# Making the destination's part of the last layer's messages one stage earlier

### Which function is being tuned?

```python
m = x @ W
ew = edge_attr[:, 3:4]
ea = edge_attr[:, :3] @ We + be
xi = ew * m[dst]
xj = ew * m[src]
ea = ew * ea
h = jnp.concatenate([xi, xj, ea], axis=-1) @ Wpre + bpre
...
s1 = jax.ops.segment_sum(h, dst, num_segments=n_nodes)
...
out = jnp.concatenate([m, out], axis=-1) @ Wpost + bpost
gi = out @ Wih + bih
gh = x @ Whh + bhh
...
return (1.0 - z) * n + z * x
```

### Which lines change?

The product of the destination's row and of the attributes with their weights is made for each pair in the second spreading stage, copied from PSUM into XD and stored to a DRAM tensor `own_d`. In the last stage, `raw` is one matmul per half: the lower rows of its weights are as before, the upper ones are the identity, and ENDS takes the stored product in place of the row of HH. The two turning banks of the spreading stage become one, so that the other is free for the product. In the last stage's ScalarE program the eviction of the total is put ahead of the squared mean.

```diff
+        own_d = dram("own_d", (NPAIR * P, HALF))
...
-                        nc.vector.tensor_copy(bd["ends"][q, c], PS[1][0:D, (128, 64)[h]:(192, 128)[h]]).then_inc(b, 1)
+                        nc.vector.tensor_copy(bd["ends"][q, c], i64 if h else PS[1][0:D, 128:192]).then_inc(b, 1)
+                    nc.vector.tensor_copy(bd["wd"][q, q], PS[1][0:D, 64:128]).then_inc(b, 1)
...
+        AT = [big[4 + j][0:36, 0:512] for j in range(4)]
...
+            TURNED = [PS[0], PS[0] if products else PS[1]]
+            APART = 1 if products else 2
...
+                    if products:
+                        for t in AT:
+                            nc.gpsimd.memset(t, 0.0).then_inc(sem(name + " attributes cleared"), 1)
...
+                    def attributes(i, j):
+                        down = i * -1 + (NPAIR - 1)
+                        for h in range(2):
+                            sp.dma_start(AT[j][32 * h:32 * h + 4, :], comp_d[:, bass.ds(down * PAIR + h * HALF, HALF)]).then_inc(sem(f"{name} attributes landed {j}"), 16)
+
+                    def store(i):
+                        down = i * -1 + (NPAIR - 1)
+                        sp.wait_ge(sem(name + " product kept"), i + 1)
+                        sp.sem_inc(sem(name + " sp turn"), 1)
+                        sp.dma_start(own_rows(down), XD[:, bass.ds(down * 512, 512)]).then_inc(sem(name + " product written"), 16)
...
+                        if products and began(i - 1):
+                            store(i - 1)
+                            if exists(i + 3):
+                                sp.sem_inc(sem(name + " sp turn"), 1)
+                                attributes(i + 3, (j + 3) % 4)
...
+                    def keep_product(i):
+                        down = i * -1 + (NPAIR - 1)
+                        act.wait_ge(sem(name + " product"), i + 1)
+                        nc.scalar.activation(XD[:, bass.ds(down * 512, 512)], PS[1][:], ACT.Copy).then_inc(sem(name + " product kept"), 1)
...
                         if exists(i + 2):
                             rstd(i + 2, k)
+                        if products and began(i - 1):
+                            keep_product(i - 1)
...
-                        if not (isinstance(i, int) and i < 2):
-                            pe.wait_ge(sem(name + " y"), i - 1)
+                        if not (isinstance(i, int) and i < APART):
+                            pe.wait_ge(sem(name + " y"), i + 1 - APART)
...
+                    def product(i, m, j):
+                        down = i * -1 + (NPAIR - 1)
+                        pe.wait_ge(sem(name + " kept"), i + 1)
+                        if not (isinstance(i, int) and i == 0):
+                            pe.wait_ge(sem(name + " product kept"), i)
+                        nc.tensor.matmul(PS[1][:], bd["wd"][:], HH[:, bass.ds(down * 512, 512)], start=True, stop=False)
+                        pe.wait_ge(sem(f"{name} attributes landed {j}"), 32 * m + 32)
+                        nc.tensor.matmul(PS[1][:], attw[:], AT[j], start=False, stop=True).then_inc(sem(name + " product"), 1)
...
                         if exists(i + 4):
                             turn(i + 4, n + 2, k)
+                        if products and began(i - 1):
+                            product(i - 1, m if j else m - 1, (j + 3) % 4)
                         if exists(i + 3):
                             centre(i + 3, 1 - k, 4 + (j + 3) % 4)
...
-        spread("s3")
+        spread("s3", products=True)
...
-                        sp.dma_start(AT[h], comp_d[:, bass.ds(i * PAIR + h * HALF, HALF)]).then_inc(sem("l3 attr landed"), 16)
-                        sp.dma_start(ENDS[h][D:P, :], HH[h * D:(h + 1) * D, bass.ds(i * 512, 512)]).then_inc(sem("l3 hd landed"), 16)
+                        sp.dma_start(ENDS[h][D:P, :], own_rows(i)[h * D:(h + 1) * D, :]).then_inc(sem("l3 own product landed"), 16)
...
                 def body(i, r, k):
+                    act.wait_ge(sem("l3 total"), i + 1)
+                    nc.scalar.activation(OT, PS[3][:], ACT.Identity, bias=col(C_POST)).then_inc(sem("l3 out"), 1)
                     if exists(i + 1):
                         mean_squared(i + 1, 1 - k)
-                    act.wait_ge(sem("l3 total"), i + 1)
-                    nc.scalar.activation(OT, PS[3][:], ACT.Identity, bias=col(C_POST)).then_inc(sem("l3 out"), 1)
...
-                    pe.wait_ge(sem("l3 attr landed"), 32 * i + 32)
...
-                    for h in range(2):
-                        nc.tensor.matmul(PS[1 + h][:], attw[:], AT[h], start=True, stop=False)
-                    pe.wait_ge(sem("l3 hd landed"), 32 * i + 32)
+                    pe.wait_ge(sem("l3 own product landed"), 32 * i + 32)
                     for h in range(2):
                         pe.wait_ge(sem("l3 hs"), 2 * i + h + 1)
-                        nc.tensor.matmul(PS[1 + h][:], bd["ends"][:], ENDS[h], start=False, stop=True).then_inc(sem("l3 raw"), 1)
+                        nc.tensor.matmul(PS[1 + h][:], bd["ends"][:], ENDS[h], start=True, stop=True).then_inc(sem("l3 raw"), 1)
```

More of the change, by code:

```diff
@@ L159, in gnn_kernel @@
             "sumA", "sumB", "ends", "mmA", "mmB", "xxA", "xxB", "mq", "xq", "u0",
-            "z", "r", "in", "hz", "hr", "hn")}
+            "z", "r", "in", "hz", "hr", "hn", "wd")}
         BEFORE = sb("BEFORE", [P, 8 * P])
@@ L164, in gnn_kernel @@
             bd[name] = BEFORE[:, n * P:(n + 1) * P]
-        attw = sb("attw", [4, P])
+        attw = sb("attw", [36, P])
         sel = sb("sel", [P, 2])
@@ L654, in _ @@
                 for t in ("sumA", "sumB", "wews", "wa", "mmA", "mmB", "xxA", "xxB", "u0",
-                          "dz", "dr", "din"):
+                          "dz", "dr", "din", "wd"):
                     nc.gpsimd.memset(bd[t][:], 0.0).then_inc(sem("products cleared"), 1)
                 nc.gpsimd.memset(sel[:], 0.0).then_inc(sem("products cleared"), 1)
+                nc.gpsimd.memset(attw[:], 0.0).then_inc(sem("products cleared"), 1)
                 pool.wait_ge(sem("order set"), 1)
@@ L803, in _ @@
                 nc.vector.tensor_copy(t_w3p, PS[1][0:D, 64:256]).then_inc(f, 1)
-                dve.wait_ge(sem("products cleared"), 13)
+                dve.wait_ge(sem("products cleared"), 15)
                 for h in range(2):
@@ L817, in _ @@
                     nc.vector.tensor_copy(bd["wa"][q, q], t_wa[q, 0:1].broadcast_to([D, D])).then_inc(b, 1)
-                nc.vector.tensor_copy(attw[:], PS[1][0:4, 256:384]).then_inc(b, 1)
+                    nc.vector.tensor_copy(attw[32 * h:32 * h + 4, q], PS[1][0:4, 256:320]).then_inc(b, 1)
                 nc.vector.tensor_copy(bd["mmA"][:, 0:D], o_mm).then_inc(b, 1)
@@ L825, in _ @@
                 nc.vector.tensor_tensor(col(C_ATT), PS[1][:, 384:385], t_bias[:, 0:1], ALU.add).then_inc(b, 1)
-                dve.wait_ge(b, 4 + 16 + 8)
+                dve.wait_ge(b, 4 + 20 + 7)
                 nc.vector.tensor_tensor(col(C_ATT), col(C_ATT), t_bias[:, 1:2], ALU.add).then_inc(b, 1)
@@ L841, in _ @@
                 nc.vector.tensor_tensor(t_co[:], PS[4][0:D, 0:1], t_post_col[:], ALU.add).then_inc(f, 1)
-                dve.wait_ge(b, 4 + 16 + 8 + 10)
+                dve.wait_ge(b, 4 + 20 + 7 + 10)
                 for h in range(2):
@@ L846, in _ @@
                     nc.vector.tensor_tensor(t_big[7][0:D, 128 + 192 * h:192 + 192 * h], t_gin[:, 0:64], t_whh[:, 0:64], ALU.add).then_inc(b, 1)
-                    dve.wait_ge(b, 38 + 5 * h + 2)
+                    dve.wait_ge(b, 41 + 5 * h + 2)
                     nc.vector.tensor_copy(bd["dz"][q, q], t_big[7][0:D, 64 + 192 * h:128 + 192 * h]).then_inc(b, 1)
@@ L1429, in gnn_kernel, with own_rows, spread @@
         LS, RUNS = ([big[n][:, j * 256:(j + 1) * 256].bitcast(BF16) for j in range(4)] for n in (2, 3))
-        def spread(name, make_z=False):
+        AT = [big[4 + j][0:36, 0:512] for j in range(4)]
+        def own_rows(i):
+            return own_d.rearrange("(a f) c -> f a c", f=P)[:, bass.ds(i, 1), :].rearrange("f a c -> f (a c)")
+        def spread(name, make_z=False, products=False):
+            TURNED = [PS[0], PS[0] if products else PS[1]]
+            APART = 1 if products else 2
             stage_over()
@@ L1484, in _ @@
                         flags(i, i)
+                    if products:
+                        sp.wait_ge(sem(name + " attributes cleared"), 4)
+                        for i in range(4):
+                            attributes(i, i)
                     for i in range(2, 5):
@@ L1501, in body @@
                             flags(i + 4, j)
+                        if products and began(i - 1):
[3 more added lines that the diff above has]
+                                attributes(i + 3, (j + 3) % 4)
                     quads(sp, body, first=4, peel=4)
+                    if products:
+                        store(NPAIR - 1)
+                        sp.wait_ge(sem(name + " product written"), 16 * NPAIR)
```

(15 more changed lines are left out.)

### Where does the old version spend its time?

One profiled execution on the slowest core, in us unless ns is written; L12 is line 12 of the kernel. 1 busy time (PEld: TensorE's weight loads), 2 busy tenths in 40 slices (PEclk: granted clock), 3 DMA queues, 4 the chain that ended last, 5 costly groups with the idle time before them and its releaser, 6 DMA issues. The chain is left out here.

```text
span 2756.5 us, 27204 instructions
## 1 busy us (share of the span) xinstructions
PE 1891.9 (69%) x5928; PEld 935.8 (34%) x5928; DVE 1912.6 (69%) x3542; ACT 1050.2 (38%) x1723; POOL 1564.0 (57%) x1463
## 2 busy tenths in 40 slices
PE   2459999996666645435553236477777688888885
PEld 1324444443444422212221113233443233333332
DVE  6948777875888846645554758777776677777773
ACT  0000000000211124425452007588886466666663
POOL 3667666774555536657772213266663155578864
PEclk9969999998777767757776558799999799999998
DMA  2124444442222113311111433222221444444441
GB/s 71 27 77 127 117 132 132 123 127 71 49 48 48 44 51 106 114 42 25 25 26 32 129 124 118 68 77 78 82 84 61 122 125 129 129 134 135 134 133 40
DMA packets 154298, 242.29 MB, mean 88 GB/s; under 512 B 45017, under 2 KB 72900, under 8 KB 153381
## 3 DMA queue, kind: packets, MB, share of 16 engines
q1 hardware_dynamic: 111870, 203.58, 24.0%
q0 software_dynamic: 38400, 37.35, 7.2%
q10 hardware_dynamic: 3958, 0.63, 0.1%
HBM read 183.38 MB, written 66.71 MB: 91 GB/s over the span
## 5 line engine op out<-in xcount | busy, mean ns | idle before, releaser
L1148 POOL DMA_INDIRECT G<-ta,ST x400 | 393.3, 983 | 220.6 <-issue 113.4
L1033 PE MATMUL ps<-big,W0S 128*128 128x512 f32 x800 | 353.6, 595 | 7.5 <-DVE big L1073 7.5
L2227 POOL DMA_INDIRECT out_dram<-XG,SCT x200 | 229.9, 1149 | 141.1 <-issue 139.9
L890 ACT ACTIVATE SQ<-XC 128x512 f32<-128x512 f32 x150 | 94.1, 627 | 523.6 <-DVE XC L885 516.5
L970 POOL DMA_INDIRECT G<-in_x_dram,ST x200 | 198.8, 994 | 88.5 <-issue 64.8
L72 ACT ACT_TABLE_LOAD x80 | 102.6, 1283 | 319.9 <-PEq L68 315.5
L1033 PEld LDWEIGHTS ps<-big,W0S 128*128 128x128 f32 x800 | 149.1, 191 | 177.5 <-issue 169.6
L2220 POOL DMA_INDIRECT XD<-tb,ST x120 | 147.1, 1226 | 97.2 <-ACT ST L1142 62.7
L919 DVE TENSOR_TENSOR_SCAN S<-FL,CR,ps 64x512 f32<-64x512 bf16 x100 | 127.7, 1277 | 91.9 <-PE ps L1056 90.0
L1153 PE MATMUL ps<-ident,H 128*128 128x128 f32 x300 | 58.3, 327 | 186.3 <-DVE H L906 186.3
L978 POOL DMA_INDIRECT XG<-in_x_dram,ST x136 | 137.8, 1013 | 76.4 <-issue 46.4
(11 more groups left out here) (446 smaller groups left out, 4801.5 us busy)
## 6 DMA issues: line engine op xcount, KB each, us to landing
ta<-XD SPq DMA_DIRECT2D x50, 256.0 KB
Y<-XD SPq DMA_DIRECT2D x50, 256.0 KB, 2.4
W0S<-ew_d SPq DMA_DIRECT2D x25, 512.0 KB
TY<-rcnt_d SPq DMA_DIRECT2D x25, 512.0 KB
ta<-in_x_dram SPq DMA_DIRECT2D x25, 500.0 KB, 5.6
tb<-in_x_dram SPq DMA_DIRECT2D x25, 500.0 KB, 6.3
G<-in_x_dram SPq DMA_DIRECT2D x50, 224.0 KB
out_dram<-XG SPq DMA_DIRECT2D x50, 224.0 KB
```

What stands on the lines that cost most here:

```text
L1033: ins = nc.tensor.matmul(PS[2 + 2 * h + m][:], W0S[:, g, 2 * m:2 * m + 2, :].rearrange("p l o -> p (l o)"), MASKED[h][g], start=(g == 0), ...
L1148: nc.gpsimd.indirect_dma_start(G[k][:, c, :], None, table, bass.IndirectOffsetOnAxis(ap=ST[k][:, 0, c:c + 1], axis=0)).then_inc(sem(f"{nam ...
L2227: nc.gpsimd.indirect_dma_start(out, bass.IndirectOffsetOnAxis(ap=SCT[:, k, c:c + 1], axis=0), ROW[k][:, c, :], None, bounds_check=N - 1, o ...
```

### How long did it take before?

| What | Value |
|---|---|
| device time, median of 3 runs | 2758.41 us (2755.76 to 2762.0) |
| time of the profiled execution | 2758.42 us |
| span of the profiled execution | 2756.5 us |
| TensorE busy | 1891.9 us (69%) |
| VectorE busy | 1912.6 us (69%) |
| ScalarE busy | 1050.2 us (38%) |
| GpSimd busy | 1564.0 us (57%) |
| 1670 to 1765 us (second spreading): busy TensorE, VectorE, ScalarE | 53.97, 81.76, 61.77 of 95 us, granted clock 0.82 |
| 2300 to 2700 us (last layer): busy TensorE, VectorE, ScalarE | 357.72, 301.03, 254.03 of 400 us, granted clock 0.98 |

### Did it help?

Slower: a run takes 4.5% more time than it did.

| | Before | Changed |
|---|---|---|
| device time, median of 4 runs | 2757.67 us | 2878.95 us (2873.1 to 2894.37) |
| ratio, 95% interval | 1 | 1.045 (1.0434 to 1.0465) |
| time and span of the profiled execution | 2758.42, 2756.5 us | 2894.37, 2892.7 us |

The change costs 121 us. The profiled execution is the slowest of the changed kernel's four, so the trace shows 136 us.

A forecast was written before the change was run, and what follows sets the result against it. The last stage was taken as bound by a VectorE and ScalarE chain, the second spreading stage by a new TensorE-ScalarE loop. +43 us for its turns, about +5 for its ends and 3 back made +45: 2803 us, 2783 to 2828 (8 in 10).

The forecast's parts named there:

- The step that failed: the clock: Second spreading stage: most turns at the full clock, period about 6.2 us against 4.46, so +43 us over 25 turns.
- the ring: Second spreading stage: closed loop of TensorE and ScalarE through one PSUM bank; 5.7 us at full clock, near 9 at half.
- the length of the ring: Second spreading stage, full clock: four matmuls about 3.6 us plus three ScalarE operations 2.1 us, together 5.7 us.
- the ends of the stage: Second spreading stage: last product, copy and store after the last scan, and eight more early loads, add about 5 us.
- The last stage: Last layer's stage: VectorE and ScalarE chain keeps the period about 22.8 us; only the start gains, perhaps 3 us.
- The rival that TensorE sets the last stage's pace: Last stage: giving back some 4 us in 24 turns outweighs 48, ending near 2710 us; faster by over 0.2%: 0.06.

### Why was the prediction wrong?

The direction and the place were right, the size was not: 45 us were forecast (2803, at most 2828), 121 came.

**The cause of the outcome.** The change put the product, on TensorE, ahead of the centring and averaging of later pairs, and its inputs, on ScalarE, behind the Ln and Exp of that average. Neither engine can then run ahead: product, centring, averaging, Ln, Exp, copy, keep and the next product follow one another, and the second spreading stage goes from 4.2 to 9.0 us a turn, 115 us over 24 turns. With the product merely moved behind the averaging, all work and all transfers the same, the kernel took 2793.3 us, 38 over the kernel before instead of 121: 83 us were the order, with what it did to the clock. With the product left in its place but only eight columns wide the kernel still took 60 us more than before, so about half of the cost stays when nearly all of the added matmul work is gone.

**The step that failed: the clock.** The prediction priced the ring at 5.7 us at the full clock and near 9 at the half one, and then took most turns to run at the full clock, without a reason for it, for a period of 6.2 us. The stage's clock fell from 0.84 to 0.61 and the turns looked at closest took 10.4 us. With eight idle-filling transposes added to each turn the clock was 0.95, the period 6.5 us and the kernel 46 us faster. So of the 115 us about 24 x (6.5 - 4.2) = 55 are the ring at nearly the full clock and 24 x (9.0 - 6.5) = 60 go with the lower clock. That the added transposes raised the clock is measured; that the ring's wait is what lowers it is argued. The page before had the warning: at 0.84 the stage was not at the full clock throughout even while VectorE set its pace, and the ring puts a wait for ScalarE, 1.8 us with nothing to do, into each turn of TensorE. The wait alone doesn't fix the level: a turn of the same ring between two waits of 1.8 and 2.1 us took 8.4 us at a granted clock of 0.80. The Trainium skill tells of a related pattern on the page "TensorE: Matmul & The Clock Gate", section "HAM oscillation — how this bites in real kernels": a wait for a transfer after each burst of matmuls lets the clock be throttled, and the next burst starts cold. The trace agrees in part: the matmuls behind the wait of 1.8 us take 2.07 us instead of 1.02, but in that turn those just ahead of the next wait are at the half clock too, with 1.91 us. The same page of the Trainium skill, in "Part 4: PE-mode transpose", says that transposes in that mode don't engage the full clock, as they don't count as busy in the same way. Here nothing but transposes was added and the clock rose from 0.61 to 0.95, so for these float32 transposes the measurement decides otherwise.

**A term that was too small: the length of the ring.** 5.7 us were forecast for the full clock, 6.72 were measured. The prediction had the single PSUM bank close the ring and counted three operations of ScalarE. A fourth stands in it, the keep of 0.62 us that the next product reads; the two matmuls of the product start 1.05 us apart and not closer, and the hand-overs between engines make up the rest. As the period taken for the sum was 6.2 us, and the stage with the clock at 0.95 had 6.5, this is worth only some 7 us of the miss. (The period of before, read from three turns as 4.46 us, is 4.2 over all 24; that is worth 6 us more.) The bank was not even needed to close it: with the product's copy moved ahead of Ln and Exp, the next product waited just as long for the keep.

**A term that was too small: the ends of the stage.** About 5 us were forecast for the start and end. The start got 2.5 us longer, the end 12.7. The product trails the scans, so when the last scan is done two to three products remain, each a round of product, copy and keep at the clock of 0.50 that the stretch shows: they are 5.28 us apart (products at 1880.75, 1886.03 and 1891.31), and then comes the store.

**The last stage: right.** Two claims were made: that its 22.8 us turn runs through VectorE and ScalarE and would not shorten, and that about 3 us come back at its start. The turns are 22.79 to 22.88 us before and after, but for the last two. With the last stage's part of the change alone it took 612.9 us instead of 615.9, and 613.1 with the whole change and the product moved behind the averaging. In the profiled run of the whole change this shows as 615.7, because TensorE's averaging matmuls, which are on the chain in the last two turns, ran at the half clock for longer there: those turns took 20.98 us each, where those of before took 19.68. The rival that TensorE sets the last stage's pace is out.

**What stays open.** Some 7 us of the profiled difference lie ahead of the changed stage. The kernel before with one turning bank, which has nothing changed up to there, was 3.4 us later at that point too, so part of it differs from run to run; the rest was not looked into. With the product moved behind the averaging, 38 us remain: in the profiled runs 19 in the turns, 11 at the stage's end, 2 at its start. In those turns the queue that issues the transfers waits for others only 9.1 us, so its three more transfers a turn may set the pace; that was not tested.

### What carries over to other kernels?

When work moves into a pipelined stage, don't only add up each engine's busy time: write down, engine by engine, what stands ahead of and behind the new instruction in its program, and look for a ring through two engines' orders; here the same work cost 121 us in one place of the program and 38 in another. Put a by-product last in its engine's turn, behind everything that feeds the stage's look-ahead. And price a ring with the clock that it will itself bring about: a TensorE that stops for another engine in every turn may run its matmuls at 2.07 us in place of 1.02.

### What did the runs show of the hardware?

More work on TensorE made the changed kernel faster. Eight more transposes a turn, in a stretch of waiting, took the granted clock of the stage from 0.61 to 0.95 and the kernel from 2879.0 to 2832.6 us. What TensorE did, beside its clock: busy 8.62 of 10.40 us in a turn, with one stop of 1.8 us, the clock 0.50 in that turn, but 0.80 in a turn of 8.4 us of the same kernel with stops of 1.8 and 2.1 us around it. In the kernel with added transposes it stopped for 1.0 to 1.1 us in the turns read, at 0.95 over the stage; with the product moved behind the averaging for 1.0 to 1.2 us in most turns, also at 0.95; with the product only eight columns wide for 2.1 to 2.2 us at 0.75; with ScalarE's copy of the product ahead of Ln and Exp for 1.6 to 1.8 us at 0.78; in the kernel before, 15 stops of 28.4 us in all, the longest of 5.2, at 0.84. What the chip goes by was not settled by these runs.
